# A graph layer that streams its adjacency: a limit of 2 MB on what is in flight in the last quarter

**Profiler page.** How to read it: one execution, slowest core, us unless ns; L and a number is a source line. 1 busy time by engine, 2 the same in 40 slices (tenths; PEclk the granted TensorE clock), 3 DMA queues, 4 the chain that set the end, 5 groups by cost and what they waited for, 6 DMA issues and landing times.

```text
span 119.2 us, 1821 instructions; the slowest of 8 cores (116.3 to 119.2 us)
## 1 busy us (share of the span) xinstructions
PE 83.5 (70%) x778; PEld 41.8 (35%) x778; DVE 71.3 (60%) x95; ACT 12.1 (10%) x23; POOL 1.3 (1%) x13
## 2 busy tenths in 40 slices
PE   0000003999999999776666786998489967998891
PEld 0000002124223322112111433754244956987770
DVE  0000758968959689999987067559540197037852
ACT  4000271130040320000000030000002000000000
POOL 4000000000000000000000000000000000000000
PEclk9999999999999999999999999999999999999999
DMA  3988999999999999999999999999999999999300
GB/s 88 267 266 272 327 338 313 355 319 346 338 335 322 355 341 344 322 355 352 346 333 341 344 344 324 357 335 346 338 344 330 346 352 306 315 282 312 131 18 11
DMA packets 6343, 36.09 MB, mean 303 GB/s; under 512 B 960, under 2 KB 1728, under 8 KB 2496
## 3 DMA queue, kind: packets, MB, share of 16 engines
q1 hardware_dynamic: 6192, 35.92, 90.9%
q10 hardware_dynamic: 144, 0.07, 0.2%
HBM read 35.72 MB, written 0.26 MB: 302 GB/s over the span
## 4 chain that ended last, share of the span: by engine, by line
DMA 58%; DVE 25%; PE 5%; ACT 4%; issue 3%; SPq 2%; DVEq 0%
DMA ring<-adj 48%; DMA x_sb<-x 10%; DVE h L262 4%; DVE acc L303 4%; DVE neg_mean L260 4%; PE agg L368 4%; DVE var L270 4%; DVE h L282 3%; ACT sq L205 3%; SPq L170 1%; PE quarters L385 1%; DVE rstd L277 1%; ACT std L210 1%; DVE corr L280 1%; DVE neg_mean L261 1%
## 5 line engine op out<-in xcount | busy, mean ns | idle before, releaser
L368 PE MATMUL agg<-ring,h 128*64 128x128 f32 (+2 forms) x512 | 62.0, 386 | 11.0 <-DMA ring<-adj 10.9
L368 PEld LDWEIGHTS agg<-ring,h 128*64 128x64 f32 x512 | 30.8, 137 | 43.3 <-issue 21.4
L303 DVE TENSOR_TENSOR acc<-acc,ring 128x2048 f32<-128x2048 f32 (+4 forms) x17 | 32.2, 1892 | 6.4 <-DMA ring<-adj 5.3
L303 DVE TENSOR_TENSOR acc<-ring 128x2048 f32<-128x2048 f32 (+1 forms) x4 | 8.6, 2157 | 12.0 <-DMA ring<-adj 12.0
L414 PE MATMUL h_tr<-ident,h 128*128 128x128 f32 x4 | 1.1, 428 | 19.7 <-DVE h L282 19.7
L385 PE MATMUL quarters<-ring,ones 128*32 128x512 f32 (+2 forms) x142 | 12.5, 454 | 0.9 <-DMA ring<-adj 0.9
L260 DVE TENSOR_REDUCE neg_mean<-x_sb 128x16 f32<-128x1024 f32 (+1 forms) x5 | 5.0, 998 | 12.5 <-DMA x_sb<-x 12.5
L233 ACT COPY quarters_sb<-quarters 128x128 f32<-128x128 f32 (+2 forms) x4 | 1.5, 372 | 66.3 <-PE quarters L385 66.3
L414 PEld LDWEIGHTS h_tr<-ident,h 128*128 128x128 f32 x4 | 0.7, 218 | 19.7 <-issue 19.7
L205 ACT ACTIVATE sq<-h 128x1024 f32<-128x1024 f32 (+1 forms) x5 | 4.4, 886 | 26.2 <-DVE h L262 26.2
L270 DVE TENSOR_REDUCE var<-sq 128x16 f32<-128x1024 f32 (+1 forms) x5 | 5.0, 1003 | 3.4 <-ACT sq L205 3.4
(11 more groups left out here) (31 smaller groups left out, 19.6 us busy)
## 6 DMA issues: line engine op xcount, KB each, us to landing
ring<-adj SPq DMA_DIRECT2D x29, 1024.0 KB, 28.7
x_sb<-x SPq DMA_DIRECT2D x1, 2048.0 KB, 11.7
ring<-adj SPq DMA_DIRECT2D x1, 768.0 KB, 34.1
ring<-adj SPq DMA_DIRECT2D x1, 576.0 KB, 33.4
ring<-adj SPq DMA_DIRECT2D x2, 256.0 KB, 23.3
ring<-adj SPq DMA_DIRECT2D x1, 448.0 KB, 31.2
ring<-adj SPq DMA_DIRECT2D x1, 320.0 KB, 29.7
ring<-adj SPq DMA_DIRECT2D x2, 128.0 KB, 16.0
```

The source lines that it names most:

```text
L303: nc.vector.tensor_tensor(acc[b][:, 0:width(i)], so_far, loaded(i), ALU.add).then_inc(loads_added, upto - counted[0])
L368: last = nc.tensor.matmul(agg[b][half * D:(half + 1) * D, 0:W], h[:, tile * D:(tile + 1) * D], loaded(i)[:, t * W:(t + 1) * W], start=(til ...
```

**Starting point.**

- median of 3 runs: 120.53 us (120.5 to 120.86)
- the profiled execution: its time, its span (slowest core): 121.15 us, 119.2 us
- spans of the 8 cores: 116.3 to 119.2 us
- TensorE, VectorE busy: 83.5 us (70%), 71.3 us (60%)
- queue of the loads: share of 16 DMA engines' span: 90.9%
- mean rate over the span: 303 GB/s
- chain of waits: DMA, VectorE, TensorE: 58%, 25%, 5%

**Task.**

```python
h = jnp.maximum(_layernorm(x, axis=-1), 0.0)          # x: 8192 x 64, float32
deg = jnp.sum(adj, axis=1, keepdims=True)             # adj: 8192 x 8192, float32, 0 or 1
nb_agg = adj @ h / jnp.maximum(deg, 1.0)
out = jnp.concatenate([h, nb_agg], axis=1) @ W.T      # W: 64 x 128
return x + jax.nn.relu(out)
```

**Patch.**

`LOADS` splits the transfers of the last two blocks (128 columns wide, so 8 tiles are half a megabyte). From the fourth transfer of the third block on, SyncE waits before each issue until the transfers in front of it, itself counted, come to no more than 2 MB (16384 bytes a partition) that may not have landed. `ADDED` and `DEGREES` are fitted to the new transfers.

```diff
-LOADS = ((4,) * 16, (8,) * 8, (16,) * 4, (16, 12, 9, 7, 5, 4, 4, 3, 2, 2))
+LOADS = ((4,) * 16, (8,) * 8, (16, 16, 8, 8, 8, 8), (8, 8, 6, 6, 8, 8, 5, 4, 4, 3, 2, 2))
+PACED = (2, 3)
+PACED_BYTES = 16384
...
-    + tuple((2, k) for k in (0, 1, 2)) \
-    + tuple((3, k) for k in (0, 1, 2, 3, 4, 5, 6))
+    + tuple((2, k) for k in (0, 1, 2, 3)) \
+    + tuple((3, k) for k in (0, 1, 2, 3, 4, 5, 6, 7, 8))
...
-    [((2, 3), "sum", 2, 0, 16), ((2, 3), "load", 3, 0, 16)],
-    [((3, 0), "load", 0, 12, 16), ((3, 2), "sum", 1, 9, 12), ((3, 4), "sum", 3, 5, 9),
-     ((3, 9), "sum", 6, 0, 5), ((3, 9), "load", 7, 0, 3), ((3, 9), "load", 8, 0, 2), ((3, 9), "load", 9, 0, 2)],
+    [((2, 4), "sum", 3, 0, 16), ((2, 4), "load", 4, 0, 8), ((2, 5), "load", 5, 0, 8)],
+    [((3, 6), "sum", 5, 5, 8), ((3, 11), "sum", 8, 0, 5), ((3, 11), "load", 9, 0, 3), ((3, 11), "load", 10, 0, 2),
+     ((3, 11), "load", 11, 0, 2)],
...
+    paced = at[PACED[0]][PACED[1]]
...
                     sp.wait_ge(loads_added, i - SLOTS + 1)
+                if i >= paced:
+                    landing = max(j for j in range(i) if 4 * sum(width(m) for m in range(j, i + 1)) > PACED_BYTES)
+                    sp.wait_ge(*landed(landing))
                 src = adj[before:before + P * width(i)].rearrange("(p e) -> p e", p=P)
                 sp.dma_start(loaded(i), src).then_inc(slot_landed[i % SLOTS], 16)
```

**Outcome.** The kernel now needs 2.2% more time.

The changed kernel takes 123.22 us (median; 122.49 to 123.57) against 120.52 us of the kernel before on the same chip: a ratio of 1.0222, with a 95% interval of 1.0179 to 1.0265. It is slower, by 2.7 us. The ratios in this document leave out executions in which one die ran slower than usual: two of the six with four loads issued in halves, and one of seventeen of the kernel before on the same chip as those six.

What follows compares the result with a forecast made beforehand. Bound by the adjacency stream, TensorE close behind. Landing 0.5 to 1 us earlier, TensorE following through 0.8 us fewer degree sums, additions costing mostly hidden tenths: 120.5 less 0.7 gives 119.8 us, range 118.4 to 122.0 us.

Steps and rivals of the forecast that it cites:

- the last landing sets the end: End of the kernel: last landing near 113.9 us and TensorE's end at 114.66 us, 0.8 us apart, both set the end.
- 2 MB would keep the slowest engine busy: Paced loads: a 2 MB queue, 6 us of work, exceeds an issue's 2.7 us median; 0.5 to 1 us off the last landing.
- idle fast engines give bandwidth back: Adjacency stream under the limit: fast DMA engines idle, and the slow one gains where they share the memory's bandwidth.
- engines run ahead of each other by about 1 MB: Last block's loads before the change: about 1 MB lies ahead of its turn in transfers that lack their slowest engine.
- the smaller transfers cost a few tenths, mostly hidden,: Vector additions: more and smaller ones cost a few tenths of a us, mostly hidden.
- TensorE saves about 0.8 us of degree sums: Last block: degree sums leave TensorE 15 tiles instead of 23, about 0.8 us, so its end can follow the landing.
- The way to the other side: Last 5.5 MB: engines go dry in turn, losing 5 to 10% of rate, 1 to 1.5 us, for 121.8 us; slower: 0.28.

**Why the prediction was wrong.**

The main cause of the slowdown is the limit of 2 MB itself: put alone on the old transfers, it takes 121.91 us against 119.91 us, a ratio of 1.0173 (1.0113 to 1.0233). The half-megabyte transfers without the limit add the rest: 120.95 us, 1.008 (1.0033 to 1.0127). Shares of busy DMA engines show the difference. Over the 24 us from 86 to 110 us, in the mean of the cores, the engines stood idle 2.1 us longer than in the kernel before with the limit alone, 1.2 us longer in the changed kernel, and 0.1 us longer with the new transfers and no limit.

- **That the last landing sets the end** held. It moved from 112.3 to 114.3 us in the mean of the cores, and from there to the end it took 5.1 us before and 5.3 us after.
- **That 2 MB would keep the slowest engine busy, and that what the idle ones leave would speed it up, for 0.5 to 1 us off the last landing,** is the step that failed: the last landing came 2.0 us later. The prediction set 2 MB, 6 us of work, against the issue alone. But an issue under the limit waits for the landing of an earlier load, and that contains more than the work in the queue. On the slowest core the median half-megabyte load landed 5.0 us after its issue with a limit of 1 MB, 7.3 us with 2 MB and 12.8 us with 4 MB; at the 332 GB/s of before, those limits are 3.2, 6.3 and 12.6 us of work. The limit over the landing time gives 210, 287 and 328 GB/s, and the mean rates of all cores from 92 to 98 us were lower still, 197, 272 and 308. The engines ran out of work while the issue waited: their mean share in that stretch was 0.69, 0.85 and 0.99. At 1 MB the kernel took 130.65 us (one execution). With 4 MB the stream was as fast as with no limit, and so was the mean core (118.17 and 118.18 us), but the slowest core was not: the kernel took 121.86 us, a ratio of 1.0186 (1.0118 to 1.0254), and why stays open. The Trainium skill (DMA: Bandwidth & Descriptors, "Anatomy of one DMA — SWDGE (gpsimd) path") gives about 2.0 us of fixed cost per transfer issued from GpSimd, mostly until the last byte is confirmed. The loads here are issued from SyncE, and no run shows that figure for them; the last 32 KB store from SyncE, issued when every load had landed, landed in 1.5 us.
- **That idle fast engines give bandwidth back** did not hold for the stream as a whole. From 92 to 98 us the changed kernel's rate divided by its share of busy engines was 320 GB/s (272 by 0.85), and without the limit, with the same transfers, 299 (294 by 0.985). From 98 to 104 and from 104 to 110 us it was the other way round: 289 and 300 with the limit, 315 and 327 without. From 86 to 110 us it is 309 GB/s with the limit, 320 without and 325 in the kernel before. So the idle time explains about half of the 0.74 MB that the changed kernel had moved less by 110 us (1.2 us at 325 GB/s are 0.38 MB); why the busy engines moved less as well is open.
- **That engines run ahead of each other by about 1 MB** fits what followed, but was put to the wrong use: a limit in completed transfers counts what the fast engines have already delivered as in flight. The Trainium skill (DMA: Bandwidth & Descriptors, "Why a DMA increments its semaphore by 16 and not by 1") says that up to 16 engines finish independently and only all 16 counts mean that the data is there. The trace of the changed kernel agrees. On its slowest core one issue waited until 99.9 us for a half-megabyte load issued at 93.2 us, whose first count came 2.7 us after its issue, the eighth 3.8 us and the last 6.6 us; from 98 to 101 us the engines' share was 0.82. Over all cores the half-megabyte loads under the limit had their eighth count after 4.8 us and their last after 6.6 us in the median. How much of the loss is this lag and how much the rest of the landing stays open; an issue that waits for only half of the engines was not measured.
- **That the smaller transfers cost a few tenths, mostly hidden,** looked at VectorE alone and was too low: without the limit they cost 1.0 us (120.95 against 119.91). Where that arises is known only in part. With the new transfers and no limit the engines were busy at a share of 0.985 from 92 to 98 us and moved 294 GB/s, not 332; but from 98 to 110 us they moved 312 and 317, more than the 303 and 309 of before, and the last landing came only 0.3 us later. Moving TensorE's product with the sum away from its wait left 1.0062 (1.0025 to 1.0099) of the 1.008. Issuing four loads of the old kernel as halves of a row, with nothing else changed, lowered the rate from 341 to 293 GB/s (86 to 92 us) and gave a ratio of 1.0207. That overshoots, and it does not show that the length of the rows is the cause, since the new transfers, with rows as short (4 KB and less), ran faster than the old ones from 98 us on.
- **That TensorE saves about 0.8 us of degree sums** brought nothing that shows: the time after the last landing did not shrink.
- **The way to the other side** that was named, engines going dry in turn for 1 to 1.5 us, is near what happened, and too small: the limit alone cost 2.0 us, and the 1.0 us of the smaller transfers was left out. The time came out at 123.22 us, above the range, which ended at 122.0 us.

**What to carry to other kernels.**

A limit on bytes in flight has to cover the rate times the time from issue to landing under load, and that time includes the landing itself and the lag between engines; read it from the rows of issues to landing, and don't set the limit against the cost of an issue. Shortening the queue gained nothing in this stream, which ends when its bytes have been moved: with 4 MB in flight the last landing came at 112.6 us, as with no limit. Before splitting transfers for a smoother end, measure the split by itself; here it cost 0.8% without any limit.

**What was not expected of the hardware.**

- The issue of a load took longer the more was in flight. From 60 us on its median on the slowest core was 2.7 us in the kernel before, 1.5 us with the new transfers and no limit, 0.38 us with 4 MB in flight and 0.33 us with 2 MB.
- On the changed kernel's core 5, TensorE had been idle for most of 107 to 109.5 us (busy 0.71 of 2.5 us), and then ran at about half clock (0.51), the lower of its two levels (1.2 of 2.4 GHz), from 110 to 113 us. A mean clock below 0.99 showed on 15 of 32 core executions of the changed kernel and on 26 of 200 of the kernel before. In the changed kernel those 15 took 120.0 us in the mean and the other 17 took 119.1 us, still some 2 us more than the 116.9 us of the kernel before, so the clock isn't the main cause. With the limit alone it showed on 5 of 32, and the cores were as slow with it as without it (118.48 and 118.57 us).
